# Similarity one row later behind the turns, products and GpSimd's splits reordered around the search for the kept neighbours, and two small VectorE steps in another form

### What does this kernel compute?

```python
# x: (64, 128, 512) f32, adj: (128, 128)
def _ada_gcn(xn, weight, bias):              # layer 0, xn = x transposed to (512, 64, 128), weight = adj
    x_norm = xn / jnp.maximum(jnp.linalg.norm(xn, axis=-1, keepdims=True), 1e-12)
    mean_sim = jnp.einsum('nbl,mbl->nm', x_norm, x_norm) / B      # 512 x 512, a sum over 64 rows
    k = max(int(N * 0.3), 1)                                       # 153 neighbours kept per row
    _, idx = jax.lax.top_k(mean_sim, k + 1)
    ...                                                            # own index dropped
    A = jnp.where(mask, mean_sim, 0)
    deg = A.sum(axis=0)
    dinv = jnp.where(deg > 0, jax.lax.rsqrt(deg), 0)
    An = dinv[:, None] * A * dinv[None, :]
    xw = jnp.einsum('nbl,lo->nbo', xn, weight)
    return jnp.einsum('sd,sbl->dbl', An, xw) + bias

x = _layernorm(x + _L0_gnn_ref(x, adj, L0_gnn_bias))
x = _layernorm(x + _L1_gnn_ref(x, adj, adj, L1_gnn_bias))   # two layers with W = adj * adj
x = _layernorm(x + _L2_gnn_ref(x, adj, adj, L2_gnn_bias))
x = _layernorm(x + _L3_gnn_ref(x, adj, W_lang, W_grav, W_V, W_O, ...))  # two attention-like graphs
```

### Which lines change?

TensorE: the products of similarity rows 0 and 1 stand three rows behind the turn instead of two, and at the start the products of rows 0 and 1 come after the four turns of the first group and ahead of the turns of the second. The count of found rows comes ahead of the third weight product, and half of that product moves behind the degrees. ScalarE: the high parts of W_V are copied before the search, the splits of x all ahead of the last search, and the copies of the weight products are moved up by one or more places in it. VectorE: the two small steps of `guess` are written as tensor_scalar with an accumulator instead of tensor_tensor with a broadcast operand; `xw_rest(0, 0)` changes places with `m_rest(0)`. GpSimd: the split of the second weight product waits for the end of the search and stands ahead of the low parts of the normalised graph instead of behind them.

```diff
@@ -197,6 +197,7 @@
         row_dev = sb("row_dev", [P, T], F32)
         ladder = sb("ladder", [P, 2 * STEPS + 4], F32)
         step_of = sb("step_of", [P, T, 2 * STEPS + 3], F32)
+        unused = sb("unused", [P, 2], F32)
         near = sb("near", [P, T, 2], F32)
         bound = sb("bound", [P, T, STEPS + 2], F32)
         move = sb("move", [P, T, STEPS], F32)
@@ -239,6 +240,7 @@
 
         w_in = [sem(f"w_in{k}") for k in range(4)]
         front_free = sem("front_free")
+        rows_kept = sem("rows_kept")
         prod_used = sem("prod_used")
         mhi_done = sem("mhi_done")
         w_hi = sem("w_hi")
@@ -338,7 +340,7 @@
         DEG_BANK = bank[1]
         RS_LINKS, DG_LINKS = 5, 10
 
-        AHEAD, LAG = 2, 2
+        AHEAD, LAG = 2, 3
 
         BY_SIGNS = [0, T - 1]
         SIGNS_MIDDLE = 2 * K_KEEP - 1 - N
@@ -533,11 +535,18 @@
 
 
             eng.wait_ge(const_set, 5)
-            for n in range(NB + LAG):
-                if n < NB:
-                    turn_x(n // G, n % G)
-                if n >= LAG:
-                    similarity(n - LAG)
+            for n in range(G):
+                turn_x(0, n)
+            similarity(0)
+            similarity(1)
+            turn_x(1, 0)
+            similarity(2)
+            turn_x(1, 1)
+            turn_x(1, 2)
+            for n in range(LAG, NB):
+                similarity(n)
+                if n + LAG + 1 < NB:
+                    turn_x((n + LAG + 1) // G, (n + LAG + 1) % G)
 
             def turn_row(i):
 
@@ -793,14 +802,14 @@
                 product(0, d, triangle=True)
             for d in range(T):
                 product(1, d, triangle=True)
+            count_found()
             product(2, 0, triangle=False, some=range(2))
-            count_found()
-            product(2, 0, triangle=False, some=range(2, T))
 
             eng.wait_ge(prod_used, 2 * T)
             eng.wait_ge(adj_made, 2)
             xw(0, 0)
             degrees()
+            product(2, 0, triangle=False, some=range(2, T))
             xw(0, 1)
             product(2, 1, triangle=False, some=range(2))
             spread_degrees()
@@ -954,6 +963,7 @@
                 if more:
                     root(q + AHEAD)
             split_hi(NGA - 1, 3)
+            split_w_hi(2, range(T))
 
             eng.wait_ge(sim_done, NB)
 
@@ -1027,7 +1037,6 @@
                 if k == 0:
                     deviation(1)
             count_signs(0, bound_of(0, STEPS), STEPS)
-            split_w_hi(2, range(T))
             split_w_hi(3, range(T))
             copy_cross(2)
             copy_row(2)
@@ -1149,27 +1158,27 @@
                 for b in some:
                     normalised(o_two[g][:, b, :], g, 3, b).then_inc(o_act, 1)
 
-            x_split(0, 0)
-            x_split(0, 1)
+            for b in ROWS:
+                x_split(0, b)
             deviation(3)
+            copy_product(GRAV, 0)
             count_signs(3, bound_of(3, 0), 0)
-            x_split(0, 2)
+            copy_product(GRAV, 1)
             count_signs(3, bound_of(3, 1), 1)
-            copy_product(GRAV, 0)
+            copy_product(GRAV, 2)
             count_signs(3, bound_of(3, 2), 2)
-            copy_product(GRAV, 1)
+            copy_product(GRAV, 3)
             count_signs(3, bound_of(3, 3), 3)
-            copy_product(GRAV, 2)
+            copy_product(LANG, 0)
             count_signs(3, bound_of(3, 4), 4)
-            copy_product(GRAV, 3)
+            copy_product(LANG, 1)
             count_signs(3, bound_of(3, STEPS), STEPS)
-            x_split(0, 3)
-            for d in range(T):
-                copy_product(LANG, d)
+            copy_product(LANG, 2)
+            copy_product(LANG, 3)
             eng.wait_ge(dg_link, 1)
             eng.activation(dcol[:, 1, :], dcol[:, 0, :], ACT.Sqrt).then_inc(dg_sqrt, 1)
+            xw_split(0, 0)
             product_hi(0)
-            xw_split(0, 0)
 
             eng.preload_act_table_set("natural_log_exp_and_others")
             xw_split(0, 1)
@@ -1377,11 +1386,11 @@
 
                 eng.wait_ge(row_root, t + 1)
                 steps = len(LADDER)
-                linked(t, eng.tensor_tensor(step_of[:, t, :], ladder[:, 0:steps],
-                                            row_dev[:, t:t + 1].to_broadcast([P, steps]), ALU.mult))
+                linked(t, eng.tensor_scalar(step_of[:, t, :], ladder[:, 0:steps], row_dev[:, t:t + 1], None, ALU.mult,
+                                            ALU.add, accum_out=unused[:, 0:1]))
                 ready(t)
-                ins = eng.tensor_tensor(near[:, t, :], step_of[:, t, NEAR:NEAR + 2],
-                                        row_mv[:, t, 0:1].to_broadcast([P, 2]), ALU.add)
+                ins = eng.tensor_scalar(near[:, t, :], step_of[:, t, NEAR:NEAR + 2], row_mv[:, t, 0:1], None, ALU.add,
+                                        ALU.add, accum_out=unused[:, 1:2])
                 if t in BY_SIGNS:
                     ins.then_inc(near_set, 1)
                 else:
@@ -1596,6 +1605,7 @@
             gather()
             add_kept(3)
             ready("sum")
+            eng.sem_inc(rows_kept, 1)
 
             def m_rest(d):
 
@@ -1637,8 +1647,8 @@
             dg(eng.scalar_tensor_tensor(out=dcol[:, 5, :], in0=dcol[:, 3, :], scalar=1.5, in1=dcol[:, scaled_keep, :],
                                         op0=ALU.add, op1=ALU.mult))
             assert k[0] == DG_LINKS
+            xw_rest(0, 0)
             m_rest(0)
-            xw_rest(0, 0)
             eng.wait_ge(dg_link, DG_LINKS)
 
             def normalised_graph(t):
@@ -2190,12 +2200,14 @@
                 x_rest(0, b)
             for d in range(T):
                 split_product(GRAV, d)
+
+            eng.wait_ge(rows_kept, 1)
+            for d in range(T):
+                split_product(LANG, d)
             for t in range(0, T, 2):
                 eng.wait_ge(anhi_done, t + 1)
                 eng.tensor_tensor(an_lo[:, t, :], an_f[:, t, :], an_hi[:, t, :],
                                   ALU.subtract).then_inc(an_low_pool, 1)
-            for d in range(T):
-                split_product(LANG, d)
             for b in ROWS:
                 x_and_bias(0, b)
             for b in ROWS:
```

### What does the profiler show before the change?

One profiled execution on the slowest core, in us unless ns is written; L12 is line 12 of the kernel. 1 busy time (PEld: TensorE's weight loads), 2 busy tenths in 40 slices (PEclk: granted clock), 3 DMA queues, 4 the chain that ended last, 5 costly groups with the idle time before them and its releaser, 6 DMA issues.

```text
span 333.5 us, 5675 instructions; the slowest of 8 cores (330.3 to 333.5 us)
## 1 busy us (share of the span) xinstructions
PE 274.5 (82%) x2076; PEld 178.3 (53%) x2076; DVE 250.6 (75%) x582; ACT 163.2 (49%) x332; POOL 153.6 (46%) x204
## 2 busy tenths in 40 slices
PE   0369888888878899999969979797588997989980
PEld 0236656666655677999736545332333664556430
DVE  0885888877888864398986848899888947767984
ACT  2563654556664565594273735332553245331353
POOL 2444556666656579417718299551231023010431
PEclk9996999999999999999979999989699999999996
DMA  6966334443334330401600000000000000000024
GB/s 157 335 208 251 130 126 144 176 188 126 128 126 131 122 126 2 129 3 29 227 0 0 3 0 3 0 0 0 3 0 1 2 2 0 0 2 0 2 95 157
DMA packets 7580, 26.13 MB, mean 78 GB/s; under 512 B 896, under 2 KB 1024, under 8 KB 5632
## 3 DMA queue, kind: packets, MB, share of 16 engines
q1 hardware_dynamic: 7552, 25.76, 23.4%
HBM read 23.66 MB, written 2.10 MB: 77 GB/s over the span
## 4 chain that ended last, share of the span: by engine, by line
DVE 41%; PE 39%; ACT 12%; issue 5%; DMA 2%; POOL 1%; DVEq 0%; ACTq 0%
DVE ss L1287 11%; PE bank L511 6%; PE bank L490 6%; PE bank L491 5%; PE bank L492 5%; DVE arena L1316 5%; ACT t_sb L906 4%; PE bank L516 3%; PE bank L513 3%; PE bank L503 3%; DVE arena L1768 3%; DVE stats L1703 3%; PE bank L514 2%; DMA h_sb<-x_turned 2%; DVE t_sb L1684 1%
## 5 line engine op out<-in xcount | busy, mean ns | idle before, releaser
L511 PE MATMUL bank<-arena 128*128 128x512 f16 (+3 forms) x256 | 71.7, 306 | 16.1 <-DVE arena L1316 16.1
L917 ACT ACTIVATE arena<-bank 128x512 f16<-128x512 f32 x64 | 38.0, 593 | 46.4 <-PE bank L503 46.4
L516 PE MATMUL bank<-arena 128*128 128x384 f16 (+1 forms) x192 | 53.6, 279 | 0.0
L513 PE MATMUL bank<-arena 128*128 128x384 f16 (+1 forms) x192 | 53.5, 279 | 0.0
L503 PE MATMUL bank<-ident,y_f 128*128 128x128 f32 x256 | 41.0, 287 | 13.5 <-POOL y_f L2049 13.5
L514 PE MATMUL bank<-arena 128*128 128x128 f16 x256 | 50.2, 222 | 0.0
L1287 DVE TENSOR_REDUCE ss<-t_sb 128x8 f32<-128x1024 f32 x32 | 38.9, 1215 | 14.9 <-ACT t_sb L906 14.9
L1316 DVE TENSOR_TENSOR arena<-bank,arena 128x512 f16<-128x512 f32 x64 | 42.5, 681 | 7.2 <-ACT arena L917 7.2
L503 PEld LDWEIGHTS bank<-ident,y_f 128*128 128x128 f32 x256 | 31.9, 149 | 14.3 <-issue 12.3
L511 PEld LDWEIGHTS bank<-arena 128*128 128x128 f16 x256 | 25.3, 99 | 21.3 <-ACT arena L917 16.7
L490 PE MATMUL bank<-arena 128*128 128x512 f16 (+1 forms) x100 | 31.9, 335 | 5.1 <-DVE t_sb L1679 2.0
(11 more groups left out here) (283 smaller groups left out, 672.3 us busy)
## 6 DMA issues: line engine op xcount, KB each, us to landing
o_sb<-x_turned SPq DMA_DIRECT2D x3, 1024.0 KB, 8.0
t<-x_turned SPq DMA_DIRECT2D x3, 1024.0 KB, 6.0
wg_both<-x_turned SPq DMA_DIRECT2D x3, 1024.0 KB, 6.0
wl_both<-x_turned SPq DMA_DIRECT2D x3, 1024.0 KB, 5.9
h_sb<-x_turned SPq DMA_DIRECT2D x3, 1024.0 KB, 5.9
arena<-x_own SPq DMA_DIRECT2D x2, 1024.0 KB, 8.5
h_sb<-x_turned SPq DMA_DIRECT2D x2, 512.0 KB, 7.1
o_sb<-L_gnn_W_grav SPq DMA_DIRECT2D x1, 1024.0 KB, 6.3
```

What stands on the lines that cost most here:

```text
L511: last = eng.matmul(S_BANK[t][:, r], hi[:, c], hi[:, r], start=first, stop=False)
L513: eng.matmul(S_BANK[t][:, off], hi[:, c], lo[:, off], start=False, stop=False)
L516: last = eng.matmul(S_BANK[t][:, off], lo[:, c], hi[:, off], start=False, stop=False)
L917: eng.activation(xn_part(q, HI, b), XT_BANK[n % len(XT_BANK)][:, :], ACT.Copy).then_inc(xnhi_done, 1)
```

### How long did it take before?

| | |
|---|---|
| time, median of 3 | 335.68 us (334.97 to 353.24) |
| profiled execution | 335.26 us, span of its slowest core 333.5 us |
| granted TensorE clock | 0.961 to 0.971 of full speed, all cores |
| TensorE busy | 274.5 us, 82% of the span |
| VectorE busy | 250.6 us, 75% |
| ScalarE busy | 163.2 us, 49% |
| GpSimd busy | 153.6 us, 46% |
| chain of waits, by engine | VectorE 41%, TensorE 39%, ScalarE 12%, issue 5%, DMA 2%, GpSimd 1% |
| largest lines of that chain | sums of squares (L1287) 11%, high products of the similarity (L511) 6%, low parts (L1316) 5%, squares (L906) 4% |

### What was expected?

The prediction took the turn-stage loop, 7.21 us a group with no engine full, and waits around the search as bounds; 9 + 1.5 + 2 + 1.5 = 14 us off 335.7 was given as 321.5 us, range 315 to 328.

### Did it help?

New time over old: 0.945, so faster.

| | before | after |
|---|---|---|
| time, median | 335.82 us | 317.21 us (316.53 to 317.35) |
| ratio | | 0.945, 95% interval 0.9425 to 0.9474 |
| span of the profiled slowest core (core 4 in both) | 333.5 us | 315.5 us |
| granted clock, mean of a core | 0.961 to 0.971 | 0.964 to 0.969 |

The ratio leaves out one execution of the kernel before, 353.24 us, that fell in a slower state of the chip.

The account below looks back on a forecast made before the run.

Parts of the forecast that it names:

- The turn stage, forecast 10.5 us: Turns of the similarity stage: 9 us from a shorter loop plus 1.5 us from the new start.
- 9 for the loop: Turn stage: a group takes 6.4 us instead of 7.21, 0.8 us less in each of 11 periods.
- 1.5 for the new start: Start of the turn stage: the new order there saves one delay, 1.5 us.
- The ladder of steps in the search: Search, row 2: the ladder's two small VectorE steps lose about 1.5 us of waiting.
- The first layer norm: First layer norm: GpSimd ends its splits earlier, which unblocks small VectorE steps, 1.5 us.
- The search, forecast 2 us net: Around the search: degrees nearly 3.5 us earlier, less 1.3 us of product work moved behind them, leaving 2 us.
- the waits of 2.46 us: Around the search: earlier copies remove TensorE's 2.46 us wait, the count ahead of the product VectorE's 1.34 us.
- nearly 3.5: Search: the degrees should come nearly 3.5 us earlier.
- the 1.3 us of product work: Behind the degrees: 1.3 us of product work moves there and reduces the search's gain.
- The prediction's way to the other side: GpSimd's multiplies and second-product split block VectorE's small steps: loop stays 7.1 us, degrees lose the search's gain, 334 us.

### Why was the prediction right, and which of its terms were wrong?

The prediction said 321.5 us, with 315 to 328; measured were 317.2. Direction, place and main mechanism were right. The main cause is one more row of distance between a row's turn (its four transposes on TensorE) and its products: before, a turn stood in TensorE's program behind the previous row's products, these waited for VectorE's low parts, and ScalarE reached the next group's root and square only behind that turn, so a group of four rows took 7.21 us with no engine full. With the new order of turns and products alone in the kernel before, the time was 321.3 us against 335.1, so this is 14 of the 18.6 us. The new time was forecast 4.3 us too high, by terms that partly cancel; a small part is a slip, as 335.7 less the 14 us of the sum is 321.7. Some luck is in this: had the search given the 2 us forecast for it, the time would have been about 317.2 less 2.4, or 314.8 us (an estimate), just outside the range. By the spans of core 4 the turn stage gave 5.1 us more than forecast, the search 2.4 less, and the part from the first layer norm on 1.3 more.

- **The turn stage, forecast 10.5 us (9 for the loop, 1.5 for the new start), measured 15.6.** The forecast step was that the loop would close through the sums of squares in about 6.2 us, 6.4 with GpSimd in the way. In the changed kernel eight or nine groups of a core take 5.9 us, because TensorE itself is full: it waits 0.35 us of 63, and one row costs it 1.47 us, four rows 5.88. The wrong assumption was that the small step ssm (VectorE's lower bound on the sums of squares, 128x16 elements) lasts 0.61 us or more. In these traces it is that long where it starts inside a GpSimd multiply. In the kernel before it started at 87.72 and ended at 88.33, within 0.04 us of the end of such a multiply (started 87.25, 1.04 us long); in the changed kernel it starts between two multiplies and takes 0.17. The 6.5 us that was nearly forecast is the loop's other pattern: it is there in the last two groups, with ssm at 0.9 us, and with three rows of distance in the simple loop four of the eight cores ran in it throughout, 324.6 us in all. The gain of 1.5 us forecast for the new start was not there: among cores in the short pattern the turns took 113.6 to 114.5 us with it and 112.5 to 113.4 without. What it does is another thing, to put all cores in the short pattern, which is worth 3.2 us in the metric. Moving GpSimd's two 0.62 us steps on the bias rows behind the turns keeps that pattern to the end: ssm 0.16 or 0.17 everywhere, 315.2 us, though the intervals of the two times touch.

- **VectorE's steps held by GpSimd, a mechanism used twice in the forecast.** The ladder of steps in the search (its two small steps now tensor_scalar with an accumulator): forecast 1.5 us, 1.47 measured from the first row's statistics to the last's. With tensor_tensor back in the changed kernel, and GpSimd's split of the second weight product behind the graph again, its last step near took 1.07 us again and that stretch 27.8 us instead of 26.6. The first layer norm: forecast 1.5 us, measured 2.8 on core 4 from the first sum of layer 0 to the end (1.0 to 3.2 on the eight cores). In the kernel with both parts undone that stretch went up from 131.4 to 133.2 us on the eight cores to 134.5 us or more on six of them, and was 133.1 on two. Of the 2.8 us, two small steps alone are 1.8 us. Before, in the timeline of core 4, they run inside three multiplies of GpSimd:

```profile
208.10 3.88 POOL L2148 TENSOR_TENSOR arena<-t_sb,arena 128x512 f16<-128x512 f32 x3
209.81 1.08 DVE L1716 TENSOR_TENSOR r_t<-r_t,half_var 128x4 f32<-128x4 f32 x1
210.93 1.08 DVE L1717 SCALAR_TENSOR_TENSOR rstd<-r_t,r 128x4 f32<-128x4 f32 x1
```

  After, they begin when these have ended:

```profile
190.77 3.91 POOL L2158 TENSOR_TENSOR arena<-t_sb,arena 128x512 f16<-128x512 f32 x3
194.74 0.16 DVE L1726 TENSOR_TENSOR r_t<-r_t,half_var 128x4 f32<-128x4 f32 x1
194.94 0.16 DVE L1727 SCALAR_TENSOR_TENSOR rstd<-r_t,r 128x4 f32<-128x4 f32 x1
```

  The Trainium skill, page "SBUF — State Buffer", section "Who interferes with whom", says that a VectorE instruction with two SBUF inputs contends with a GpSimd instruction that reads SBUF, and one in a mode with two ports with any GpSimd instruction, the later of the two waiting for the whole of the other; tensor_scalar can enter such a mode, but not in the form that also writes out its accumulator. The traces agree: 1.07 us for 128x2 elements as tensor_tensor beside a GpSimd multiply, 0.21 us with the accumulator beside the same GpSimd work.

- **The search, forecast 2 us net, measured a loss of 0.4 us on core 4.** The forecast sum has no term of its own for the ladder, so its 1.47 us belong in these 2 us; without them the search lost 1.8. TensorE's degree products did start 3.4 us earlier against the turn stage, as forecast (nearly 3.5). But the waits of 2.46 us (TensorE, for a copy) and 1.34 us (VectorE, for the count of found rows) had been taken as gains, though the end of the search sets this stage: on cores whose clock stayed at 1.00 in both kernels the stretch from the last row's statistics to the first degree step went only from 18.0 to 17.5 us. TensorE now had no work left ahead of the search's end and waited 2.07 us for the found rows. Behind it, on core 4, the stretch from the first degree step to the normalised graph grew from 2.54 to 5.46 us. Of these 2.92 us, 1.25 are there without any fall of the clock (3.79 us on cores 0 and 2), near the 1.3 us of product work that the forecast put behind the degrees; the other 1.67 go with the granted clock, 0.65 from 165 to 172 us, where the kernel before had 1.00 in the 16 us from its degree products on. The forecast had no term for that. With half a weight product put back ahead of the degrees, and the count between the halves, the changed kernel took 314.9 us, 3.14 us from degree step to graph on all cores. With the count alone put back it took 318.4 us, so the count's place is not the reason; the first theory on that fell. The prediction's way to the other side, GpSimd's split of the second product beside the degree chain, is there but small: VectorE's ten steps of that chain take 1.66 us instead of 1.34.

The clock fell in the kernel before as well, but ahead of the degrees and not behind them: on six of eight cores to 0.50 (1.2 GHz) soon after the wait of 2.46 us, and over 9 us or more ahead of the degrees. It made the stretch from the last row's statistics to the first degree step 19.0 to 19.4 us there instead of 18.0. With the half product ahead of the degrees no core left 1.00 from 158 to 174 us; in the changed kernel six of eight fell to 0.50 behind the wait of 2.07 us. On cores 1, 5 and 6 that was over by 164 to 165 us and the stretch took 3.8 us; on cores 3, 4 and 7 it lasted to 169 or 170 us and the stretch took 5.2 to 5.5. The Trainium skill, page "TensorE: Matmul & The Clock Gate", Part 1, says that the throttled clock is the default and activity releases it. The traces agree around the search: on core 4 the clock fell at 163 us, behind the wait that ended at 161.52, and came back at 170 with TensorE busy from 165 us on.

What stays open: why the clock fell on six cores of the changed kernel and not on cores 0 and 2, whose TensorE waited as long (2.08 us on both, clock 1.00). What decides which pattern a core's turn loop takes at its start was seen only in the phase of ssm against GpSimd's multiplies, not in what sets that phase.

### What carries over to other kernels?

Find the loop that ties the engines before adding up busy shares: here no engine was full, the period was set by a turn queued behind products that waited for VectorE, and one more row of distance between producer and consumer, with a start that keeps all cores in the short pattern, was worth 4% of the kernel. Where a small VectorE step in a loop shares its time with GpSimd, compute the period for both cases, held and not held, and expect cores to differ; the slowest decides. When the engine that is not last gets faster, look for work to keep in front of its next wait: here half a weight product cost 2.3 us when it was moved behind that wait.

### What did the runs show of the hardware?

A loop over three engines with a small step that GpSimd can hold ran in two patterns of 5.9 and 6.5 us a group in the same program: with three rows of distance in the simple loop, four of eight cores kept to 6.5 us and four ran 5.9 us until the last two groups. A GpSimd step of 0.62 us came ahead of the change from short to long, and without it the change did not come. One held step alone did not do it: with the new turn order alone, ssm took 1.03 us once on core 5, early in the stage, and 0.16 in the next group.

A wait of TensorE of 2 to 3 us was followed by a granted clock of 0.50 on some cores and 1.00 on others of the same run, and the metric takes the slowest core. In the kernel before the wait was 2.46 us, and cores 0 and 3 stayed at 1.00. With the ladder and the split undone it was 2.84 us on core 2, with 0.50 from 166 to 174 us, and 2.83 us on core 0, with 1.00 in the same 8 us.

In the dense similarity stage of the changed kernel, from 33 to 96 us, all eight cores were granted 1.00 while they ran the same work.
